# Layer 1 of a two-layer decoder step on one Trainium2 core: the input norm's statistics moved from slot 11 to slot 6 of a turn, with GpSimd's power step moved from slot 12 to slot 8.5

### What is the reference?

```
x = x + tanh(g) * expert_outputs(x)              # layer 0's end: six expert rows per token are added
x = x + tanh(g_xattn[1]) * attention(layernorm(x), ctx, ctx)     # 16 heads of 16
x = x + tanh(g_ffn[1]) * spikes(relu(layernorm(x) @ W_fc.T)**2 @ W_proj.T)
```

### What does the change do?

Two lists of places are written out: `stats_at` for the three statistics steps on DVE and `power_at` for POOL's power step. For groups 2 to 7 the statistics go from 11, 13.4, 13.6 to 6, 7.5, 7.8, and the power from 12 to 8.5. Group 1 keeps its places (14, 16.4, 16.6 and 15); group 0 has its own steps and isn't touched. `normalise` and the gathers keep their places in the lists.

```diff
             norm_at = lambda g: NORM_X + 3 if g == 1 else NORM_X
+            stats_at = lambda g: (14, 16.4, 16.6) if g == 1 else (6, 7.5, 7.8)
+            power_at = lambda g: 15 if g == 1 else 8.5
...
-                    steps += ([(norm_at(g), moments_x), (norm_at(g) + 2.4, more_moments_x), (norm_at(g) + 2.6, last_moments_x),
+                    steps += ([(at, step) for at, step in zip(stats_at(g), (moments_x, more_moments_x, last_moments_x))]
+                              + [
                                (norm_at(g) + 4.2, normalise, 0), (norm_at(g) + 4.8, normalise, 1)]
...
-                    steps = [(norm_at(g) + 1, power_x)]
+                    steps = [(power_at(g), power_x)]
```

### Where does the old version spend its time?

The page is one execution under the profiler, slowest core; times in us unless marked ns, Lnnn a source line. Parts: engine busy times, 40 slices in busy tenths (PEclk is TensorE's granted clock), DMA queues, the critical chain, the costliest instruction groups (busy, mean ns, idle before and its releaser), DMA issues.

```text
span 1322.1 us, 26576 instructions
## 1 busy us (share of the span) xinstructions
PE 1026.5 (78%) x8609; PEld 705.9 (53%) x8609; DVE 862.7 (65%) x1995; ACT 641.4 (49%) x1130; POOL 619.7 (47%) x889
## 2 busy tenths in 40 slices
PE   4998898888715888889634466988988888899886
PEld 2655565555404878788611223555555554566564
DVE  3775666666653666776645654767868686888654
ACT  2332333333433667677511253665656665676762
POOL 0156786778982112111188888084655647000000
PEclk9999999998756999999957677998989898999997
DMA  8343553323236888798664475354555546111110
GB/s 306 134 158 132 197 222 129 124 102 110 106 119 189 267 277 283 237 299 281 222 171 139 79 152 84 92 97 102 113 100 119 96 100 111 51 51 51 43 34 16
DMA packets 125428, 188.26 MB, mean 142 GB/s; under 512 B 21872, under 2 KB 98288, under 8 KB 124784
## 3 DMA queue, kind: packets, MB, share of 16 engines
q1 hardware_dynamic: 93040, 133.06, 31.4%
q0 software_dynamic: 32256, 53.50, 17.4%
HBM read 98.15 MB, written 75.24 MB: 131 GB/s over the span
## 4 chain that ended last, share of the span: by engine, by line
POOL 15%; PE 14%; issue 8%; DVE 7%; ACT 2%; DMA 2%; SPq 1%; DVEq 1%; POOLq 0%; ACTq 0%
POOL x_tok L2004 12%; PE bank L348 7%; PE bank L1631 3%; DVE row_max L1881 3%; PE bank L1587 1%; SPq L1436 1%; DMA inverse<-den_mid 1%; PE bank L1545 1%; PE bank L1568 1%; DVEq L1946 1%; ACT hid L1731 1%; DMA den_mid<-den_inv 0%; POOL rstd L2036 0%; ACT prob L1707 0%; DVE spikes L1947 0%
## 5 line engine op out<-in xcount | busy, mean ns | idle before, releaser
L2004 POOL DMA_INDIRECT x_tok<-ys,y_row x144 | 233.5, 1621 | 42.4 <-issue 42.4
L1881 DVE TENSOR_REDUCE row_max<-bank 128x2 f32<-128x512 f32 x256 | 164.1, 683 | 38.4 <-PE bank L1545 31.7
L1707 ACT ACTIVATE prob<-bank 128x512 f32<-128x512 f32 x256 | 137.7, 590 | 81.3 <-PE bank L1568 63.7
L1007 POOL DMA_INDIRECT xs<-w_hi,slot_row x144 | 146.4, 1016 | 61.9 <-DVE slot_row L894 39.6
L1276 POOL COPY row_share<-row_tile 128x1 f32 x224 | 41.4, 233 | 196.4 <-DMA row_tile<-xs 168.7
L2040 POOL TENSOR_TENSOR rstd_f<-var_eps_f,minus_half 128x2 f32<-128x2 f32 x16 | 14.3, 897 | 218.8 <-DVE var_eps_f L1775 218.8
L1545 PE MATMUL bank<-k_stack,q_stack 48*128 48x256 f16 x512 | 55.2, 296 | 71.6 <-DVE row_max L1881 65.5
L1631 PE MATMUL bank<-w_hi,hid_half 128*128 128x256 f16 x512 | 95.5, 275 | 0.2 <-DVE hid_half L1936 0.2
L1115 PE MATMUL bank<-ident,row_tile 128*128 128x128 f16 x896 | 62.2, 225 | 39.8 <-issue 24.2
L348 PE MATMUL bank<-xt_tile,w_routed 128*128 128x128 f16 x1344 | 88.8, 223 | 0.0
L1162 ACT ACTIVATE xt_tile<-bank 128x1024 f16<-128x1024 f16 x56 | 57.4, 1025 | 55.6 <-PE bank L1115 54.5
(11 more groups left out here) (236 smaller groups left out, 2565.1 us busy)
## 6 DMA issues: line engine op xcount, KB each, us to landing
row_tile<-xs SPq DMA_DIRECT2D x224, 144.0 KB, 3.2
ys<-y_tile SPq DMA_DIRECT2D x56, 512.0 KB, 4.2
w_routed<-in_weights_r SPq DMA_DIRECT2D x4, 2048.0 KB
inverse<-den_mid SPq DMA_DIRECT2D x64, 128.0 KB
xs<-zeros SPq DMA_DIRECT2D x32, 144.0 KB, 3.3
ctx_t<-in_ctx SPq DMA_DIRECT2D x8, 512.0 KB
ct_mid<-ct SPq DMA_DIRECT2D x8, 512.0 KB
ct<-ct_mid SPq DMA_DIRECT2D x8, 512.0 KB
```

The lines of the kernel that those rows point to most:

```text
L1007: nc.gpsimd.indirect_dma_start(xs[:, :], bass.IndirectOffsetOnAxis(slot_row[p][:, tt, k:k + 1], axis=0), x_whole[g % 3][:, tt, :], None) \
L1707: nc.scalar.activation(prob[:, h % NPR, :, :], seconds.bank((n, h))[:, :], ACT.Exp, scale=float(HD) ** -0.5).then_inc(seconds.reader((n, h ...
L1881: V.tensor_reduce(row_max[n % PAIR][:, :, m, j], firsts.bank((n, 2 * j + m))[:, :].rearrange("p (q k) -> p q k", q=2), AX_X, ALU.max).then ...
L2004: nc.gpsimd.indirect_dma_start(x_tok[g % NXT][:, tt, :], None, ys[:, :], bass.IndirectOffsetOnAxis(y_row[:, g * TT + tt, k:k + 1], axis=0) ...
```

### What were the times without the change?

| what | before |
| --- | --- |
| median of 3 runs | 1320.06 us (1312.70 to 1321.49) |
| the profiled execution | 1323.86 us, its span 1322.1 us |
| busy share of the span: PE, DVE, ACT, POOL | 78%, 65%, 49%, 47% |
| first layer-1 instruction on DVE after the layer's presets | about 666 us into the span |
| turns 3 to 6, from one group's `var_eps` to the next | 72.7, 70.2, 70.4 and 70.9 us |

### Faster or slower?

Faster: a run takes 1.1% less time than it did.

| | before | changed |
| --- | --- | --- |
| median (4 runs each) | 1317.31 us (1312.70 to 1321.49) | 1302.10 us (1298.38 to 1305.73) |
| ratio, with 95% interval | | 0.9888 (0.9849 to 0.9927) |
| span of the profiled execution | 1322.1 us | 1301.0 us |

A forecast was written before the change was run, and what follows sets the result against it. DVE was taken to stand for `rstd_f` behind POOL's queue of gathers. The terms, +6.5 - 22.5 - 2 = -18 us, took the profiled 1323.86 us to 1305.9, 1302 us on the median's scale; range 1293 to 1310.

The forecast's parts named there:

- Turns 3 to 6, -22.5: Turns 3 to 6: gathers begin 8.7 us sooner, so DVE's four waits for `rstd_f` (5.65 to 5.63 us) vanish, -22.5 us.
- What was to spare there: Turns 3 to 6: `power_f`'s result at 882.1 at the latest, DVE asks at 884.7, about 2.5 us to spare.
- Turn 2, +6.5: Turn 2: 21 gathers instead of 17 stand ahead of `power_f`, so DVE gets its result later, +6.5 us.
- DVE's stand: Turn 2, slot 6: DVE stands 10.4 us at its statistics, adding nothing, as `normalise_f` had 11.66 us of slack.
- DVE's order, -2: Turns 3 to 7: moved statistics fall into DVE's waits for PE; PE's slot 17 waits shrink, half of 4 us, -2.
- Rival (a): Turns 3 to 6: denominators' DMAs slow beside gathers, `divide` 1.7 us later each, +6.8, DVE's gain lost; 1311 us; chance 0.15.
- Rival (b): Gathers beside DVE lengthen; above 2.08 us each the wait returns, at 2.45 fully, 1337 us; chance 0.05.
- Rival (c): Turn 2: DVE's 10.4 us delay at its statistics counts in full, leaving -5.6 us, 1314 us; chance 0.10.

### Why was the prediction right?

Forecast 1302 us, measured 1302.1. On the traces' scale it was -18 and came out at -14.4; the single terms:

- **Turns 3 to 6, -22.5:** right in mechanism and size. All four waits are gone. Turn 2's `normalise_f` to turn 7's shortened by 23.2 us, to the end by 22.3. That this is POOL's queue is shown from both sides: the same gain without touching DVE's list, and no gain with four more gathers ahead and DVE's list as changed.
- **What was to spare there:** 2.5 us forecast. The gathers were through at 884.6, and DVE's result comes some 0.8 us later, at 885.4; DVE asks at 885.9. So half a microsecond, and as much in turn 5. Of the missing two, the 15 gathers took 1.4: 30.1 us instead of 28.7. In turns 4 and 6 some 2.3 us are left, though the gathers took 30.1 and 29.5 us: there DVE asks later, after its two longer waits at slot 18 (below).
- **Turn 2, +6.5:** right. From the landing that both kernels wait for to `normalise_f`, it was 38.3 us (783.24 to 821.58) and is 45.2 (777.60 to 822.78): +6.8. In A it is +7.9, since that landing itself came 1.1 us later after `var_eps` in this trace. The kernel with group 2 alone moved has +6.8 in A. That DVE's stand adds nothing was right too.
- **DVE's order, -2:** this step failed, by its place. PE's wait for row maxima at slot 17 did not go; four of the five are still 0.86 to 0.92 us. The timeline of PE, turns 3 and 7, as in the earlier trace rows:

```profile
866.61 0.40 PE L1547 MATMUL bank<-k_stack,q_stack 48*128 48x256 f16 x4 [0.92 <-DVE row_max L1883]
...
1127.99 0.39 PE L1547 MATMUL bank<-k_stack,q_stack 48*128 48x256 f16 x4 [0.86 <-DVE row_max L1883]
```

  What the order did change is DVE's own wait for PE's scores around slots 7 and 9, where the statistics now stand. DVE's timeline, the row maxima of slot 9 in turn 4, before and changed:

```profile
923.18 1.29 DVE L1881 TENSOR_REDUCE row_max<-bank 128x2 f32<-128x512 f32 x2 [0.94 <-PE bank L1545]
```

```profile
915.41 0.77 DVE L1835 BATCH_NORM_STATS2 stats_x<-x_tok 128x6 f32<-128x256 f32 x2
...
916.78 1.28 DVE L1883 TENSOR_REDUCE row_max<-bank 128x2 f32<-128x512 f32 x2
```

  At these two slots DVE waited 10.2 us for PE in turns 3 to 7 before, and 2.2 us in the changed kernel. That is so in every trace: 9.5 us or more in the three with the old places in these turns, 3.4 us or less in the seven with the new ones. This gain of 8 us hardly reached the time, by the next point: B fell by 23.2 us, and the four waits alone are 22.5.
- **Rival (a)**: its waits came, its price did not. `divide` at slot 18 waited in none of turns 3 to 6 before; it now waits 0.42, 2.24, 0.32 and 1.24 us, 4.2 in all, one of them over the 2 us that the prediction named as speaking against it. At slot 2 it is 9.5 in all instead of 5.9. Some 8 us more of these waits, then, as much as DVE's order had won. But `divide` comes hardly later after `invert` than it did: 9.84, 11.65, 9.76 and 11.12 us after it at slot 18, where it was 10.65 before, and at slot 2 the four times add up to 48.9 us instead of 49.1. What changed is that DVE is there sooner (at slot 18 after 9.4 to 9.9 us, since two of the statistics steps are gone from between) and waits. Only in turns 4 and 6 do the denominators of slot 18 come later than any did before, by 1.0 and 0.5 us at least, where the rival had 1.7 in each of four turns. So by the accounting of this trace the waits took back what the order had won. In the kernel without the late gathers they are 8.9 us less in turns 3 to 7, and B is 10.7 us shorter, which fits; no run changes the denominators' way alone.
- **Rival (b)** did not decide: 30.1 / 15 is 2.01 us a gather, under the 2.08 that was named as the point, but not by much. Of the 1.4 us more over the 15, 0.7 is the fifth gather's wait for a landing (the last part has it). The first gather of turn 3 took 1.99 us instead of the usual 1.54; it began 0.16 us after this row of DVE's timeline:

```profile
854.36 0.68 DVE L1861 TENSOR_TENSOR qk_lo<-qk,qk_hi 128x512 f16<-128x512 f32 x1
```

  That is a subtraction of two SBUF tiles, as in the earlier trace rows. It agrees with what the Trainium skill says ("SBUF — State Buffer", "Who interferes with whom"): a DVE instruction with two SBUF inputs contends with a GpSimd instruction that reads SBUF. That the issue of a gather is such an instruction no run here shows.
- **Rival (c)** is excluded by the kernel with the power at slot 12.
- **The clock** was no rival in the prediction. From turn 2's `normalise_f` to turn 3's the mean granted clock of PE was 0.93 in both kernels, and that stretch is 5.7 us shorter, the length of the wait. In the four stretches behind it was 0.92 to 0.95 before and is 0.97 to 1.00; whether that follows from the waits that are gone no run parts. Outside slots 7 and 9 DVE's waits for PE did not fall in B (20.7 us before, 24.8 now), so the clock is not seen to have shortened it.

That the median was met to 0.1 us is luck: 18 us were taken from 1320.06 us, the median of three runs, and the gain measured is 15.2 us from 1317.31, the median of four. The size of the gain was right to some 3 us.

### What carries over to other kernels?

In an engine that works its list in order, look at what stands ahead of the short instruction that others wait for, and count its time; here 15 gathers of 1.9 us stood ahead of a power of 0.7 us. Before moving the start of the whole queue forward, try moving the short instruction past a few of the long ones: that alone was worth 2.2% here, against 1.1% for the change. A gap that such a move fills can come back as the next wait: DVE's gaps at PE's scores, filled with the statistics, came back as waits for the denominators. And look for the one stage in which a moved step changes the order, not only the time: turn 2 cost a third of what the other turns won.

### What was not expected of the hardware?

- Gathers now wait for each other's landing. `add_routed` of rank 1 waits for rank 0 on the same half. In the changed kernel the fifth gather of turn 3 stood 0.98 us for it, and there are four such waits in turns 3 to 6, 4.0 us in all; the kernel before has none in these turns. They fall at slots 9 to 14, where SP issues a `stack` and a 512 KB load of `ct`; that these transfers are what delays the landing is not shown.
- The last 80 us of the kernel hold no gathers and none of the moved steps, and took 73 to 82 us in the traces, at a mean granted clock of 0.92 to 0.81. That is as large as most of the effects measured here; a single profiled span would have misjudged several of these kernels: with group 2 alone moved it was 1315.1 us, 7 us less than before, though that kernel is the slower one.
